# Computing attention scores in the pipeline step that searches them, instead of one step ahead

## The chip, the cores and the metric

The kernel runs on one core of a Trainium2 chip. The metric is the device time of one execution in microseconds, lower is better. A core has five engines with instruction streams of their own: TensorE (matmuls, PE in the profile), VectorE (DVE), ScalarE (ACT), GpSimd (POOL) and SyncE (SP, which issues DMAs). They meet only at semaphores.

## The reference

Four mixing layers and two mixtures of experts work on x of 32 images x 256 tokens x 192 channels. The diff touches one of them, the attention of layer 2, which takes each image as two halves of 128 tokens and 12 heads of 16 channels. For each token it looks up the 8 keys most similar to the query, scores all single keys and pairs of them by a determinant, and mixes the softmax outputs:

```python
sim = k @ q_i
sim = jnp.where(jnp.arange(Tn) <= i, sim, -jnp.inf)
_, top_idx = jax.lax.top_k(sim, M)
...
K = k[idx]
V = v[idx]
gram = jnp.einsum('cnd,cmd->cnm', K, K)
det = jnp.linalg.det(gram)
...
probs = jax.nn.softmax(scores / TEMP)
y_soft = probs @ outs
```

## The kernel before

The attention phase (`dpp_attention_phase`) is a software pipeline written out by hand. There is no scheduler: each engine has a function `body(n, u, i, back, last)` with the order of its work in step i of image n, `steps` calls it for all images, and semaphores hold the engines together. An image has 12 steps (`STEPS`); each handles two heads for 128 query tokens. Steps 0 to 5 see 128 keys, steps 6 to 11 see 256. u is the image's buffer, n's parity. The loop over images is a hardware loop (`Fori`) of 15 rounds with two images each, between image 0 ahead of it and image 31 behind it. `counted(k)` is k + 1, since each of these semaphores starts at 1.

One pair of heads passes through the engines like this, where step i is the one in which VectorE searches it:

- TensorE `score`: the products of queries and keys into the PSUM buffer `s_ps[i % 2]` (4 instructions of fp32, L2618) and the mask added by 2 matmuls (L2620). In the kernel before, body i calls it for step i + 1.
- VectorE, step i: `max` for the 8 largest (L2497), `max_index` for their places (L2502), the index with unusable slots pushed away (L2506).
- TensorE `spread_out`, body i + 1: each index row spread over 128 partitions in four groups (L2634), copied by ScalarE (`copy_spread`, L2182).
- VectorE, step i + 2: the one-hot rows (L2515).
- TensorE `gather`, body i + 3: keys, values and norms by one-hot matmuls (L2651); ScalarE copies them out (L2192 to L2194); GpSimd multiplies the keys (`products`, L2302 to L2308).
- VectorE, step i + 4: the reduction to `dots` (L2524).

Further work hangs on the step number. VectorE does one stage of the previous image's softmax in steps 0, 1 and 3 to 7, the y reductions in steps 8 and 9 (L2480) and own_facts and the residual add in step 11; step 2 has none. ScalarE's body copies first and then waits for VectorE's stage of the same step. TensorE's body i ends, for i from 3 to 10, with `front`, a part of the next image's projections; body 10 also turns the output (`turn_output`, L2589) and body 11 begins with `project` (L2603).

`hold` is a semaphore increment that nobody waits for.

Of the kernel before, what the change touches and what calls it, by code (L numbers as in the profile page):

```python
# [26 lines left out]
def counted(n):  # L27


    return n + 1  # L30
# [86 lines left out]
def hold(eng, held):  # L117

    eng.sem_inc(held, 1)  # L119
# [1847 lines left out]
STEPS = 2 * PAIRS  # L1967
# [28 lines left out]
def dpp_attention_phase(nc, x_res, moments, consts, w):  # L1996

    with ExitStack() as ctx:
# [52 lines left out]
        a_ps = [m.ps(f"a{k}", [P, 512]) for k in range(2)]  # L2051

        names = """weights_in stats_ready moments_ready half_log dve_chain0 rstd_ready const_ready xn_ready a_psum a_sb
            rest_ready mid_ready split_ready square_ready own_ready scores_ready max_chain found_ready
            index_ready b_psum spread_ready onehot_ready gathered kv_ready own_values prod_ready dots_ready
            diff_ready exp_ready denom_ready lnd_ready gap_ready squared det_ready log_ready shifted probs_ready
            alpha_ready pv_ready y_ready yT_psum yT_ready proj_ready x_added
# [2 lines left out]
        S = {name: m.sem(name) for name in names}  # L2060
# [5 lines left out]
        def first_head(i):  # L2066

            return 6 * (i % PAIRS // 3) + i % 3

        def keys_of(t):  # L2070
            return (t + 1) * P
# [28 lines left out]
        def previous(n, u, i, k):  # L2100

            return (n - 1, 1 - u) if i == k and (whole(n) or n > 0) else None
# [5 lines left out]
        def count_of(step):  # L2108
            n, u, i = step
            return n * STEPS + i  # L2110
# [7 lines left out]
        with nc.Block() as block:  # L2118
            @block.sync
            def _(sp):  # L2120
                for dst, src in loads:
                    sp.dma_start(dst, src).then_inc(S["weights_in"], 16)
# [206 lines left out]

            @block.vector  # L2330
            def _(dve):
                for name in ("own_ready index_ready onehot_ready dots_ready diff_ready denom_ready "
                             "gap_ready det_ready shifted alpha_ready y_ready x_added").split():
                    dve.sem_inc(S[name], 1)
                moment_steps(nc, dve, stats, S["stats_ready"], S["moments_ready"], x_res, moments)
# [148 lines left out]
                def add(n, u):  # L2484
                    dve.wait_ge(S["proj_ready"], counted(n + 1))
                    xt = x_res[:, bass.ds(n * 2, 2), :]
                    tt(xt, a_ps[1][:, 0:2 * C].rearrange("p (t c) -> p t c", t=2), xt, ALU.add
                       ).then_inc(S["x_added"], 1)

                def body(n, u, i, back, last):  # L2490
                    if not (isinstance(n, int) and n == B):
                        q, t = count_of((n, u, i)), i // PAIRS
                        nk, h = keys_of(t), first_head(i)
                        dve.wait_ge(S["scores_ready"], counted(q + 1))
                        hold(dve, S["dve_held"])
                        for j in range(2):
                            nc.vector.max(sims[:, u, t, h + 3 * j, :], s_ps[i % 2][:, j * nk:(j + 1) * nk]  # L2497
                                          ).then_inc(S["max_chain"], 1)
                        for j in range(2):
                            dve.wait_ge(S["max_chain"], q * 2 + (j + 1))  # L2500
                            hold(dve, S["dve_held"])
                            nc.vector.max_index(found[:, i % 2, j, :], sims[:, u, t, h + 3 * j, :],  # L2502
                                                s_ps[i % 2][:, j * nk:(j + 1) * nk]).then_inc(S["found_ready"], 1)
                        dve.wait_ge(S["found_ready"], q * 2 + 2)
                        dve.wait_ge(S["b_psum"], counted(q * 4 - 4) if not (isinstance(q, int) and q < 2) else 1)
                        tt(index[:, i % 2, :, :].rearrange("p j a -> p (j a)"),  # L2506
                           found[:, i % 2, :, :].rearrange("p j a -> p (j a)"), absent[:, t, :],
                           ALU.add).then_inc(S["index_ready"], 1)
                    s = back(2)
                    if s:  # L2510
                        q, t = count_of(s), s[2] // PAIRS
                        dve.wait_ge(S["spread_ready"], counted(q * 4 + 4))
                        dve.wait_ge(S["gathered"], counted(q * 2 - 2) if not (isinstance(q, int) and q < 2) else 1)
                        for kt in range(t + 1):
                            ins = nc.vector.tensor_scalar(onehot[:, s[2] % 2, kt, :, :].rearrange("p k t -> p (k t)"),  # L2515
                                                          spread[:, s[2] % 2, :, :].rearrange("p k t -> p (k t)"),
                                                          key_col[:, kt:kt + 1], None, ALU.is_equal)
                        ins.then_inc(S["onehot_ready"], 1)
                    s = back(4)
                    if s:  # L2520
                        q, t = count_of(s), s[2] // PAIRS
                        dve.wait_ge(S["prod_ready"], counted(q + 1))
                        h = t * HEADS + first_head(s[2])
                        nc.vector.tensor_reduce(dots[:, h:h + 4:3, :], prod[:, s[2] % 2, :, :, :], AX.X, ALU.add  # L2524
                                                ).then_inc(S["dots_ready"], 1)
                    for k, do in ((SIMS, sim_stage), (DENOM, denom_stage), (GAP, gap_stage), (DET, det_stage),
                                  (SCORE, score_stage), (ROWS, row_stage), (ALPHA, alpha_stage)):
                        if previous(n, u, i, k):
                            do(*previous(n, u, i, k))
                    for t in range(2):  # L2530
                        if previous(n, u, i, VALUE + t):
                            y_stage(*previous(n, u, i, VALUE + t), t)
                    if previous(n, u, i, PROJECT):
                        add(*previous(n, u, i, PROJECT))
                    nxt = next_image(n, u, last)
                    if nxt and i == OWN:
                        own_facts(*nxt)

                own_facts(0, 0)
                steps(dve, body)  # L2540

            @block.tensor
            def _(pe):
# [63 lines left out]
                def score(n, u, i):  # L2607
                    q, t = count_of((n, u, i)), i // PAIRS
                    nk = keys_of(t)
                    if i == 0:  # L2610
                        pe.wait_ge(S["a_sb"], counted(n * 8 + 5))
                    if not (isinstance(q, int) and q < 2):
                        pe.wait_ge(S["found_ready"], q * 2 - 2)
                    for j in range(2):
                        h = first_head(i) + 3 * j
                        rows = slice(32 * (h % 3), 32 * (h % 3) + 32)
                        o = s_ps[i % 2][:, j * nk:(j + 1) * nk]
                        nc.tensor.matmul(o, qkT[rows, u, h // 3, t * P:(t + 1) * P], qkT[rows, u, 4 + h // 3, 0:nk],  # L2618
                                         start=True, stop=False, skip_group_check=True)
                        ins = nc.tensor.matmul(o[:, nk - P:nk], ident_bf[:, :], mask_bf[:, :], start=False,  # L2620
                                               stop=True, skip_group_check=True)
                    ins.then_inc(S["scores_ready"], 1)
# [34 lines left out]
                def body(n, u, i, back, last):  # L2657
                    if previous(n, u, i, PROJECT):
                        project(*previous(n, u, i, PROJECT))
                    if not (isinstance(n, int) and n == B):  # L2660
                        if i < STEPS - 1:
                            score(n, u, i + 1)
                        elif not last:
                            score(n + 1, 1 - u, 0)
                    s1, s3 = back(1), back(3)
                    for half in range(2):
                        if s1:
                            spread_out(s1, 2 * half)
                            spread_out(s1, 2 * half + 1)
                        if s3:  # L2670
                            gather(s3, half)
                    if previous(n, u, i, OUT):
                        turn_output(*previous(n, u, i, OUT))
                    nxt = next_image(n, u, last)
                    if nxt and FRONT <= i < FRONT + 8:
                        front(*nxt, i - FRONT)

                for k in range(8):
                    front(0, 0, k)
                score(0, 0, 0)  # L2680
                steps(pe, body)
        m.clear()

# [183 lines left out]
```

## Time and profile before

| | |
|---|---|
| median of 3 runs | 6998.81 us (6989.76 to 7008.3) |
| the profiled execution, its own time | 6989.76 us |
| its span, first to last instruction | 6987.8 us |
| TensorE matmuls busy | 5168.5 us, 74% |
| VectorE busy | 4474.2 us, 64% |
| GpSimd busy | 3262.0 us, 47% |
| ScalarE busy | 2730.2 us, 39% |
| granted TensorE clock, mean | 0.782 of full speed |

The profile is that of one execution, taken on the chip. Busy times are sums over instructions, and matmuls are pipelined. In a timeline a row is one or more like instructions in a line: start in us from the span's start, length in us, engine, line of the kernel, operation, output and inputs, count; in brackets the idle time of the engine before it and what ended it. "issue" means that it waited for nothing that the profile shows. The clock is given as a share of full speed, 2.4 GHz; 0.5 is the lower level, 1.2 GHz.

### The profile page before, as it was taken

Reading aid. Unit: us, or ns where it says so; the run is one execution under the profiler, and the core shown is the slowest. Engines: PE = TensorE matmul, PEld = TensorE weight load, DVE = VectorE, ACT = ScalarE, POOL = GpSimd, SP = SyncE. Lnnn points to the kernel's source line nnn. Section 1 sums busy time; section 2 is a strip of 40 time slices with the busy share of each in tenths; the row PEclk is TensorE's granted clock in tenths of the full one; section 3 lists DMA queues with packets and bytes.
Section 4 is the critical chain, followed back from the end, with each engine's and each line's share of the span. In section 5 each row is a group of like instructions: output and inputs, shape, how many; then the busy total and the mean of one; then the engine's idle time right before and its main releaser. Section 6 shows DMA issues by size and latency. Waiting matters only on the chain. (4 is left out here: it accounts for less than half of the span.)

```text
span 6987.8 us, 151163 instructions
## 1 busy us (share of the span) xinstructions
PE 5168.5 (74%) x50932; PEld 3955.1 (57%) x50933; DVE 4474.2 (64%) x9385; ACT 2730.2 (39%) x6866; POOL 3262.0 (47%) x4341
## 2 busy tenths in 40 slices
PE   5777766878888888888888888642990897269990
PEld 2333333756666666666666666441870676269990
DVE  5777775237999999999999989831664333212223
ACT  3333433215555555555555555422220333223330
POOL 1222222116666666666666666616226000454446
PEclk8676767988778777888777777755995997579995
DMA  4000000000000000000000000012222002111113
GB/s 137 7 5 7 5 3 6 0 7 2 2 2 2 2 2 3 2 2 2 2 2 2 3 2 2 2 41 73 75 72 76 0 0 60 48 53 45 45 43 109
DMA packets 103215, 167.29 MB, mean 24 GB/s; under 512 B 17218, under 2 KB 82507, under 8 KB 101556
## 3 DMA queue, kind: packets, MB, share of 16 engines
q1 hardware_dynamic: 68820, 80.83, 3.9%
q0 software_dynamic: 33792, 78.69, 3.6%
q8 instruction: 346, 5.67, 0.3%
q14 instruction: 257, 2.11, 0.1%
HBM read 85.54 MB, written 73.92 MB: 23 GB/s over the span
## 5 line engine op out<-in xcount | busy, mean ns | idle before, releaser
L2302 POOL TENSOR_TENSOR l2a_prod<-l2a_keys 128x64 f32<-128x64 f32 (+1 forms) x2304 | 1149.7, 527 | 785.2 <-ACT l2a_norms L2194 775.5
L2182 ACT CAST l2a_spread<-l2a_b 128x512 bf16<-128x512 f32 x1536 | 835.1, 605 | 421.2 <-PE l2a_b L2634 324.9
L2651 PE MATMUL l2a_g<-l2a_feat,l2a_onehot 128*128 128x33 bf16 x27648 | 871.3, 184 | 17.5 <-DVE l2a_onehot L2515 13.0
L2634 PE MATMUL l2a_b<-l2a_ident_bf,l2a_index 128*128 128x128 bf16 x6144 | 642.3, 259 | 306.9 <-ACT l2a_spread L2182 292.6
L2651 PEld LDWEIGHTS l2a_g<-l2a_feat,l2a_onehot 128*128 128x128 bf16 x27648 | 845.1, 101 | 23.5 <-DVE l2a_onehot L2515 23.5
L2634 PEld LDWEIGHTS l2a_b<-l2a_ident_bf,l2a_index 128*128 128x128 bf16 x6144 | 467.1, 116 | 362.8 <-ACT l2a_spread L2182 343.8
L1734 POOL TENSOR_TENSOR l_hc<-l_hs,l_bc 128x512 f32<-128x512 f32 x192 | 243.1, 1266 | 796.6 <-DVE l_hs L1808 791.9
L2618 PE MATMUL l2a_s<-l2a_qkT 32*128 32x128 f32 (+1 forms) x1536 | 541.5, 438 | 92.5 <-DVE l2a_found L2502 75.9
L2524 DVE TENSOR_REDUCE l2a_dots<-l2a_prod 128x72 f32<-128x1152 f32 x384 | 515.9, 1344 | 101.0 <-POOL l2a_prod L2308 101.0
L1903 PE MATMUL l_y<-l_hc,l_selT 128*96 128x512 f32 x384 | 311.2, 906 | 295.8 <-POOL l_hc L1734 295.7
L2515 DVE TENSOR_SCALAR l2a_onehot<-l2a_spread,l2a_key_col 128x2048 bf16<-128x2048 bf16 x576 | 491.1, 880 | 11.1 <-PE l2a_g L2651 4.1
L440 POOL DMA_INDIRECT rows_in<-l3f_dispatch_xn,l3f_dispatch_at x128 | 122.9, 960 | 646.1 <-ACT l3f_dispatch_xn L416 607.4
L652 POOL TENSOR_TENSOR l3f_w_own<-l3f_w,l3f_w_own 96x1536 fp32r<-96x1536 f32 x72 | 252.9, 3513 | 328.5 <-DVE l3f_w_own L753 328.5
L2618 PEld LDWEIGHTS l2a_s<-l2a_qkT 32*128 32x128 f32 x1536 | 272.3, 220 | 228.7 <-DVE l2a_found L2502 99.7
L695 PE MATMUL l3f_expert_h<-l3f_tT,l3f_w_own 96*128 96x256 f32 x2592 | 336.3, 289 | 8.6 <-POOL l3f_w_own L652 6.7
L2567 PE MATMUL l2a_a<-l2a_tT,l2a_wqk 96*96 96x256 f32 x1024 | 338.3, 489 | 0.7 <-ACT l2a_tT L2151 0.7
L735 ACT ACTIVATE l3f_hT<-l3f_expert_h,l3f_b 128x256 f32<-128x256 f32 x432 | 181.0, 470 | 382.1 <-PE l3f_expert_h L695 382.1
L695 PEld LDWEIGHTS l3f_expert_h<-l3f_tT,l3f_w_own 96*128 96x128 f32 x2592 | 323.0, 192 | 9.2 <-issue 7.1
L759 DVE TENSOR_TENSOR l3f_tT<-l3f_expert_tp,l3f_tT 96x512 fp32r<-96x512 f32 x72 | 49.5, 687 | 424.1 <-ACT l3f_tT L726 424.1
L2308 POOL TENSOR_TENSOR l2a_prod<-l2a_keys,l2a_feat 128x256 f32<-128x256 f32 x384 | 305.4, 795 | 0.0
L1684 ACT ACTIVATE l_dA<-l_drep,l_a_col 128x512 f32<-128x512 f32 x192 | 131.5, 685 | 413.8 <-PE l_drep L1912 408.8
L710 PE MATMUL l3f_expert_y<-l3f_w,l3f_hT 128*128 x1728 | 292.6, 326 | 0.0
(400 smaller groups left out, 11551.7 us busy)
## 6 DMA issues: line engine op xcount, KB each, us to landing
rows_in<-main_zeros SPq DMA_DIRECT2D x1, 13824.0 KB, 59.8
l2f_xg<-rows_in SPq DMA_DIRECT2D x72, 192.0 KB, 2.4
rows_out<-l2f_ys POOLq DMA_DIRECT2D x72, 192.0 KB, 2.4
l3f_xg<-rows_in SPq DMA_DIRECT2D x72, 192.0 KB, 2.4
rows_out<-l3f_ys POOLq DMA_DIRECT2D x72, 192.0 KB, 2.4
l3f_w<-in_l3f_w SPq DMA_DIRECT2D x2, 4608.0 KB, 32.5
l_xT<-in_l_xT SPq DMA_DIRECT2D x16, 384.0 KB, 3.8
main_x_res<-in_x SPq DMA_DIRECT2D x1, 6144.0 KB, 18.3
```

The lines of the kernel that those rows point to most:

```text
L695: ins = nc.tensor.matmul(h_ps[b][:, c % 2, :], w1_own[:, u, wp, h, c * P:(c + 1) * P], tT[:, u, tp_, h, :], start=h == 0 and wp == tp_, st ...
L710: ins = nc.tensor.matmul(y_ps[u][:, t * C:(t + 1) * C], hT[:, u, c, t * P:(t + 1) * P], w2[:, c, bass.ds(e, 1), :].rearrange("p a c -> p ( ...
L1903: nc.tensor.matmul(y_ps[:, :], selT[:, g, :], hc[:, g % 2, :], start=g == 0, stop=g == G - 1).then_inc(hc_used, 1)
L2182: nc.scalar.copy(spread[:, s[2] % 2, 4 * c:4 * c + 4, :], b_ps[c % 2][:, :, :]).then_inc(S["spread_ready"], 1)
L2302: nc.gpsimd.tensor_tensor(made[:, j, at:at + wide * wide, :].rearrange("p (b a) f -> p b a f", b=wide), key[:, lo:lo + wide, :].unsqueeze( ...
L2308: nc.gpsimd.tensor_tensor(made[:, :, 0:8, :], both, feat[:, u, t, h:h + 4:3, 0:HS].unsqueeze(2).broadcast_to([P, 2, SLOTS, HS]), ALU.mult) ...
L2515: ins = nc.vector.tensor_scalar(onehot[:, s[2] % 2, kt, :, :].rearrange("p k t -> p (k t)"), spread[:, s[2] % 2, :, :].rearrange("p k t -> ...
L2524: nc.vector.tensor_reduce(dots[:, h:h + 4:3, :], prod[:, s[2] % 2, :, :, :], AX.X, ALU.add).then_inc(S["dots_ready"], 1)
L2567: ins = nc.tensor.matmul(o[0:HC, j * T:(j + 1) * T], wqk[:, h, 2 * (k - 1) + j, :], tT[0:HC, h, :], start=h == 0, stop=h == 1)
L2618: nc.tensor.matmul(o, qkT[rows, u, h // 3, t * P:(t + 1) * P], qkT[rows, u, 4 + h // 3, 0:nk], start=True, stop=False, skip_group_check=True)
L2634: ins = nc.tensor.matmul(b_ps[c % 2][:, k, :], flat_index[:, at:at + 1].broadcast_to([P, P]), ident_bf[:, :], start=True, stop=True)
L2651: ins = nc.tensor.matmul(g_ps[j][:, a * FEAT:(a + 1) * FEAT], onehot[:, s[2] % 2, kt, j * SLOTS + a, :], feat3[:, s[1], kt, piece, h, :], ...
```

## The change

Score moves from one body to the next on TensorE: body i computes the scores of step i itself, not those of step i + 1, and the call ahead of the loop goes. Before it writes, `score` has to know that the buffer of step i - 2 was searched. Until now it waits for `found_ready`, on which the searches count; now it waits for a new semaphore `searched`, which VectorE's sequencer raises once a step behind the two `max_index`.

```diff
@@ VectorE, body
                             nc.vector.max_index(found[:, i % 2, j, :], sims[:, u, t, h + 3 * j, :],
                                                 s_ps[i % 2][:, j * nk:(j + 1) * nk]).then_inc(S["found_ready"], 1)
+                        dve.sem_inc(S["searched"], 1)
                         dve.wait_ge(S["found_ready"], q * 2 + 2)
@@ TensorE, score
                     if i == 0:
                         pe.wait_ge(S["a_sb"], counted(n * 8 + 5))
-                    if not (isinstance(q, int) and q < 2):
-                        pe.wait_ge(S["found_ready"], q * 2 - 2)
+                    pe.wait_ge(S["searched"], counted(q - 1) if not (isinstance(q, int) and q < 2) else 1)
@@ TensorE, body
                     if not (isinstance(n, int) and n == B):
-                        if i < STEPS - 1:
-                            score(n, u, i + 1)
-                        elif not last:
-                            score(n + 1, 1 - u, 0)
+                        score(n, u, i)
                     s1, s3 = back(1), back(3)
@@ TensorE, ahead of the loop
                 for k in range(8):
                     front(0, 0, k)
-                score(0, 0, 0)
                 steps(pe, body)
```

The new semaphore also joins the list of names and those that VectorE raises to 1 at the start.

## Rows read from the trace of the kernel before

**Rows 1.** Windows: the phase, one image, another; length, busy time (instructions) by engine, clock.
```profile
core 0: us, PE busy (x) PEld busy (x) DVE busy (x) ACT busy (x) POOL busy (x), PEclk, DMA share, GB/s
...
1585.00:4495.00 2910.00, 2444.48 (x37986) 1922.97 (x37984) 2683.90 (x5515) 1621.84 (x4735) 1975.00 (x3246) 0.78 0.01 2
2472.87:2564.06 91.19, 72.47 (x1171) 57.34 (x1167) 85.14 (x176) 50.87 (x149) 61.95 (x103) 0.83 0.01 2
3477.93:3572.76 94.83, 82.31 (x1283) 65.55 (x1280) 82.61 (x174) 53.07 (x158) 63.93 (x107) 0.75 0.01 3
```

**Rows 2.** Waits from 1600 to 4480 us: us in total, times, longest.
```profile
DVE l2a_dots L2524 <- POOL l2a_prod L2308: 96.6, 52, 2.3
...
PE l2a_s L2618 <- DVE l2a_found L2502: 73.5, 52, 4.0
...
DVE l2a_sims L2497 <- PE l2a_s L2620: 3.6, 10, 0.6
```

**Rows 3.** Timeline, TensorE and VectorE around three of the 14 jumps.
```profile
1832.72 0.48 DVE L2497 MAX8 l2a_sims<-l2a_s 128x8 f32<-128x128 f32 x2
...
1834.87 0.79 PE L2618 MATMUL l2a_s<-l2a_qkT 32*128 32x128 f32 x2 [3.21 <-issue]
...
1836.53 0.29 PE L2620 MATMUL l2a_s<-l2a_mask_bf,l2a_ident_bf 128*128 128x128 bf16 x1
...
2381.60 0.49 DVE L2497 MAX8 l2a_sims<-l2a_s 128x8 f32<-128x128 f32 x2
...
2385.68 0.29 PE L2620 MATMUL l2a_s<-l2a_mask_bf,l2a_ident_bf 128*128 128x128 bf16 x1
...
4217.77 0.48 DVE L2497 MAX8 l2a_sims<-l2a_s 128x8 f32<-128x128 f32 x2
...
4219.83 0.79 PE L2618 MATMUL l2a_s<-l2a_qkT 32*128 32x128 f32 x2 [3.19 <-DVE l2a_found L2502]
...
4221.49 0.29 PE L2620 MATMUL l2a_s<-l2a_mask_bf,l2a_ident_bf 128*128 128x128 bf16 x1
```

**Rows 4.** Groups by shape, TensorE, the phase: busy us, mean ns, idle before.
```profile
L2618 PE MATMUL l2a_s<-l2a_qkT 32*128 32x256 f32 x768 | 307.1, 483 | 43.3 <-DVE l2a_found L2502 43.1
L2618 PE MATMUL l2a_s<-l2a_qkT 32*128 32x128 f32 x768 | 234.3, 393 | 49.2 <-DVE l2a_found L2502 32.8 <-issue 16.3
```

**Rows 5.** Timeline, TensorE and VectorE, steps 9 to 11 of one image.
```profile
2459.16 3.13 DVE L2480 TENSOR_REDUCE l2a_y<-l2a_values 128x192 f32<-128x1728 f32 x1
...
2462.54 0.61 PE L2589 MATMUL l2a_a<-main_ident,l2a_y 128*96 128x128 f32 x4 [1.38 <-DVE l2a_y L2480]
...
2467.02 0.75 DVE L2497 MAX8 l2a_sims<-l2a_s 128x8 f32<-128x256 f32 x2
...
2467.58 0.23 PE L2620 MATMUL l2a_s<-l2a_mask_bf,l2a_ident_bf 128*128 128x128 bf16 x1
```

**Rows 6.** Timeline, TensorE and VectorE, step 3 of the next image.
```profile
2492.57 0.48 DVE L2497 MAX8 l2a_sims<-l2a_s 128x8 f32<-128x128 f32 x2
...
2493.96 0.75 DVE L2515 TENSOR_SCALAR l2a_onehot<-l2a_spread,l2a_key_col 128x2048 bf16<-128x2048 bf16 x1
...
2495.39 0.29 PE L2620 MATMUL l2a_s<-l2a_mask_bf,l2a_ident_bf 128*128 128x128 bf16 x1
...
2496.99 1.35 DVE L2524 TENSOR_REDUCE l2a_dots<-l2a_prod 128x72 f32<-128x1152 f32 x1 [2.27 <-POOL l2a_prod L2308]
```

**Rows 7.** Timeline, VectorE, step 1 after the jump at 2381 us.
```profile
2394.17 1.35 DVE L2524 TENSOR_REDUCE l2a_dots<-l2a_prod 128x72 f32<-128x1152 f32 x1 [0.96 <-POOL l2a_prod L2308]
```

**Rows 8.** Timeline, TensorE and VectorE, step 6 of two images.
```profile
2429.67 0.23 PE L2620 MATMUL l2a_s<-l2a_mask_bf,l2a_ident_bf 128*128 128x128 bf16 x1
2429.80 0.76 DVE L2497 MAX8 l2a_sims<-l2a_s 128x8 f32<-128x256 f32 x2 [0.34 <-DVE l2a_det L2432]
...
3069.97 0.76 DVE L2497 MAX8 l2a_sims<-l2a_s 128x8 f32<-128x256 f32 x2 [0.34 <-DVE l2a_det L2432]
...
3071.64 0.29 PE L2620 MATMUL l2a_s<-l2a_mask_bf,l2a_ident_bf 128*128 128x128 bf16 x1
```

**Rows 9.** VectorE's sequencer at L2500: duration in ns, min/median/max.
```profile
L2500 DVEq FUSED_REGOPS  x360: 46/46/64, 1649.5 to 4391.9; - x180
```

More of the change, by code:

```diff
@@ L2053, in dpp_attention_phase @@
         names = """weights_in stats_ready moments_ready half_log dve_chain0 rstd_ready const_ready xn_ready a_psum a_sb
-            rest_ready mid_ready split_ready square_ready own_ready scores_ready max_chain found_ready
+            rest_ready mid_ready split_ready square_ready own_ready scores_ready max_chain searched found_ready
             index_ready b_psum spread_ready onehot_ready gathered kv_ready own_values prod_ready dots_ready
@@ L2331, in _ @@
             def _(dve):
-                for name in ("own_ready index_ready onehot_ready dots_ready diff_ready denom_ready "
+                for name in ("own_ready searched index_ready onehot_ready dots_ready diff_ready denom_ready "
                              "gap_ready det_ready shifted alpha_ready y_ready x_added").split():
```

## The prediction

> **What bounds the kernel now.** I read the windows first, then the waits, then the timeline around single steps. The attention phase is 2910 us of the 6988 us span, and only it is touched. VectorE is busy 2684 us of it (92%), TensorE's matmuls 2444 us, all other engines less; one ordinary image of 12 steps is 91.2 us with VectorE busy 85.1 [rows 1]. So VectorE sets the time, and each microsecond that it stands idle is a microsecond of the kernel. Its whole idle time has one large item, the dots reduction waiting for GpSimd's products, 96.6 us in 52 waits; it waits for scores 3.6 us in all. TensorE, for its part, waits 73.5 us in 52 waits for the searches (`found_ready`), the wait which the diff takes away from `score` [rows 2]. That wait costs VectorE nothing by itself: an engine that is not the bound is standing still in it.
>
> Why does VectorE never wait for scores? TensorE's body i computes the scores of step i+1, so VectorE's step i finds its own scores done one body earlier. The lead of a whole body, some 7.6 us (91.2/12), is the cover that the diff removes.
>
> **The change, part by part.** The new order computes score(i) at the head of body i. TensorE then reaches it when body i-1 has ended, and VectorE's step i cannot start its first `max` before the score's end. Both instants stand in the old trace: the score group that now opens body i (of step i+1) ends where score(i) will end, if body i-1 ends where it ended. I call the start of VectorE's step i minus that end the slack. Where it is negative, VectorE will stall by that much, plus about 0.1 us for the semaphore to arrive, an estimate between nothing and the 0.25 us in which TensorE follows VectorE's y reduction (2462.29 to 2462.54) [rows 5]. I went through the 12 steps of all 32 images. At steps 1, 4, 8, 9 and 10 slack is 1 to 6 us and stays covered. The others:
>
> *A. Step 0 after the loop's jump.* The `Fori` of TensorE spans two images, so 14 times TensorE jumps back between body 11 and body 0. At each of them its matmuls stand still for 3.1 to 3.7 us before the first score, first 3.21, last 3.19; nowhere else is there such a gap before a body. The profile calls five of them "issue" and nine "found", but the search it names had ended before VectorE began its next step at 4217.77, 2 us before TensorE went on [rows 3]. Today the gap falls while VectorE already works on step 0. Afterwards score(0) comes behind it. Slack is 1832.72 - 1836.82 = -4.1 at the first, -4.4 in the middle (2381.60 - 2385.97), 4217.77 - 4221.78 = -4.0 at the last [rows 3]; over the 14 it runs from -2.6 to -8.1 and sums to -59.4. Body 11 gets longer too: it now holds score(11), 256 keys wide, where it held the 128-wide score(0) of the next image. That is 4 matmuls of 483 instead of 393 ns, 0.4 us [rows 4]. 59.4 + 14 x (0.4 + 0.1) = 66.
>
> The Trainium skill, "Runtime: NRT & Kernel Launch", section "Instruction fetch mechanics", says that a taken branch whose target is outside the window already fetched stalls the sequencer until the page has come. By that rule the gap belongs to the jump, which the diff leaves in place, and term A stands whole. Were the gap a wait on the semaphore instead, it would go with the line and the total below would be 46 us less.
>
> *B. Step 11 of the other images.* The chain hangs on VectorE itself: its second y reduction ends at 2462.29, TensorE turns the output, makes the last front, waits for ScalarE's copies, projects, and only then scores; the score ends at 2467.81, VectorE would be ready at 2467.02 [rows 5]. Slack -0.8 there, -0.7 on average; with the wider score 0.4 and 0.1, 1.2 us x 16 = 20. (In the images before a jump this stall is part of A, which is measured at the end of the same body run.)
>
> *C. Step 3, every image.* Step 2 of VectorE has no stage and lasts 3.4 us, TensorE's body 2 has waited for ScalarE, and score(3) would end at 2495.68 against a start at 2492.57: slack -3.1 (19 images) or -2.7 (12). But part of it is idle already: VectorE gets to dots 2.14 us after that start (2494.71) and waits 2.27 us for GpSimd, until 2496.99 (2.0 or 2.3 us in each image, 68.5 in all). Afterwards it gets there at 2495.68 + 0.1 + 2.14 = 2497.9 and waits for nothing [rows 6]. Net 3.0 + 0.1 - 2.2 = 0.85 us x 31 = 26.
>
> *D. Idle that goes.* After a jump VectorE waits 0.96 us for products at step 1 [rows 7], since TensorE was late and it was not. Eleven such waits and two at step 0 sum to 15 us. With VectorE itself later by A, they go: -15.
>
> *E. Steps 5 to 7.* At full clock slack is about nothing (step 6: 2429.80 - 2429.90) [rows 8]; some 0.3 us in 23 images, 7. In eight images TensorE runs at its lower level here and slack is about -2 (3069.97 - 3071.93) [rows 8]; 8 x 2.1 = 17. Step 5 gains 0.4 us by the narrower score in body 5. 24 in all.
>
> *F. Semaphores.* VectorE gets one increment a step in its sequencer. Its sequencer instructions take 40 to 46 ns [rows 9], and this one stands before a wait for the search just issued, so the search hides it: 0, at most 384 x 0.046 = 18 if it is in the open. TensorE's new wait is for searches two steps back and is met whenever it is reached. Nothing is gained from removing the old one: it stood ahead of `spread_out`, which waits for the index, some 0.4 us later in the same VectorE step. What queues behind VectorE's late `max` is all of its step: the index that TensorE's spreading needs, the one-hot rows, dots and the softmax stage that ScalarE waits for in order. So no stall is made up elsewhere; it shifts them all.
>
> *G.* The first image has no earlier image's stages and TensorE is its bound, which does the same work. 0, at most one body, 8 us. No DMA is in the phase.
>
> Sum: 66 + 20 + 26 - 15 + 24 = 121 us, on the profiled execution's 6989.8 (2 us above its span): 7111. The median of the runs shown is 9 us higher, so I give 7120, 1.7% slower.
>
> **Rivals.**
> *1. The gap at the jump was the wait.* If TensorE's 3.3 us came from the removed wait, A shrinks by 46: 7074. For it: nine rows name the search. Against: it was long done, and no other body shows it.
>
> *2. A colder TensorE.* VectorE's stalls give TensorE idle time. An image with the clock at 0.75 takes 94.8 us against 91.2 at 0.83 [rows 1]: TensorE then falls behind. Were most images so, 30 x 3.5 = 105 us would come on top, part of it already in A and E: about 7210. For it: the slacks of -8 lie in such images. Against: TensorE's work grows by nothing, and its long waits (for ScalarE, which waits for VectorE) exist today.
>
> *3. No change.* TensorE runs its bodies earlier, since score(i) no longer waits for the search; the lead so won covers the missing body. It decides if body i-1 ends 3 us earlier at steps 3 and 0. Against: in bodies 0 to 8 TensorE nearly never waits for the search (its waits lie at bodies 9 and 10), so nothing can start earlier. 7000.
>
> *4. Faster.* Spreading, which no longer stands behind a score that waits, starts up to 1.6 us sooner, the gather, ScalarE's copies and GpSimd's products follow, and VectorE's 96.6 us of waiting for products shrinks [rows 2]. It decides if the products of step 3 hang on TensorE's start and not on ScalarE. At best 80 us: 6920. Against: those products hang on ScalarE's copies behind its logarithm of VectorE's denominators.
>
> **How the numbers follow.** Chances: forecast 0.58, rival 1 0.10, rival 2 0.15, no change 0.09, faster 0.08. A measurement of this kernel tells about 0.3% (20 us) from no change. Slower 0.83, same 0.09, faster 0.08. Bounds of the forecast: A with its smallest slack, 14 x 2.6 = 36, B 12, C 12 (if the idle moves with the chain), D -15, E 0 give 45 above 6999, so 7044; A at 66, all bounds of F and the semaphore's delay, some 40, give 7160. The range reaches to rival 2 and leaves out only the last two: 7040 to 7210.
>
> **What would show it.** VectorE's `max` (L2497) should have idle time released by the mask matmul of score (L2620 now), 14 waits of about 3.5 us at step 0, some 31 of about 3 us at step 3, 16 or more of about 1.2 us at step 11: 200 us or so in all. The idle before dots should fall from 97 to under 30 us. VectorE's busy time should stay at 2684 us within 1%. TensorE's idle before the score should keep the 14 gaps and lose the rest. It would be wrong if TensorE's bodies shift earlier relative to VectorE, or if the clock in the phase leaves 0.78 by more than 0.03.

## The result, and the profile after

The changed kernel takes 7126.7 us (median of 4 runs, 7116.3 to 7138.2) against 7000.1 us before (6989.8 to 7008.3): 1.8% slower, ratio 1.0182, 95% interval 1.0161 to 1.0204. The forecast was 7120 in a range of 7040 to 7210. The profiled execution of the changed kernel took 7141.3 us, 15 us above its median, which is to be kept in mind where its waits are added up.

The windows of the 30 images in the loop, first of the kernel before, then of the one after; columns are length, busy us (instructions) of PE, PEld, DVE, ACT and POOL, granted clock:

```profile
1650.07:4399.95 2749.88, 2313.06 (x35784) 1818.79 (x35784) 2549.80 (x5221) 1532.74 (x4470) 1866.11 (x3064) 0.78 0.01 2
```

```profile
1659.73:4552.04 2892.31, 2386.69 (x35763) 1871.42 (x35760) 2524.23 (x5221) 1542.97 (x4470) 1887.91 (x3062) 0.75 0.01 2
```

The loop is 142 us longer while VectorE works 26 us less. So VectorE stands still 168 us more: 368 us after, 200 before. For what, two groups of the page of the kernel after say (L2525 is the dots reduction that was L2524):

```profile
L2525 DVE TENSOR_REDUCE l2a_dots<-l2a_prod 128x72 f32<-128x1152 f32 x384 | 515.5, 1342 | 4.3 <-POOL l2a_prod L2308 4.3
...
L2497 DVE MAX8 l2a_sims<-l2a_s 128x8 f32<-128x128 f32 (+1 forms) x768 | 240.0, 353 | 298.5 <-PE l2a_s L2620 276.5
```

The wait for products, 96.6 us before in the window of [rows 2], is down to 4.3, and the wait for scores, 3.6 before, is up to 276.5, of which 20 lie in the first image. Taking the idle time ahead of `max` step by step from the timeline of images 1 to 31 shows where: 34.6 us in 14 waits at step 0, 98.1 in 31 at step 3, 78.6 in 31 at step 6 (10.4 before), 40.3 in 30 at step 11, and what it was at steps 4, 5 and 7. Steps 1, 2, 8, 9 and 10 have none but one of 0.7 us, at step 2, a step of which the forecast says nothing.

Around a jump of TensorE's loop in the kernel after, TensorE and VectorE in order of time; this answers to [rows 3]:

```profile
2427.26 0.53 DVE L2347 TENSOR_REDUCE l2a_own<-l2a_square 128x24 f32<-128x384 f32 x1
2428.17 0.48 PE L2618 MATMUL l2a_s<-l2a_qkT 32*128 32x128 f32 x2 [3.24 <-issue]
...
2429.46 0.29 PE L2620 MATMUL l2a_s<-l2a_mask_bf,l2a_ident_bf 128*128 128x128 bf16 x1
...
2429.90 0.50 DVE L2497 MAX8 l2a_sims<-l2a_s 128x8 f32<-128x128 f32 x2 [2.11 <-PE l2a_s L2620]
```

The gap of 3.24 us is still there, though `score` no longer waits for `found_ready`, and now VectorE, done at 2427.79, waits behind it. Step 3 of another image, beside [rows 6]:

```profile
2546.96 0.29 PE L2620 MATMUL l2a_s<-l2a_mask_bf,l2a_ident_bf 128*128 128x128 bf16 x1
...
2547.40 0.50 DVE L2497 MAX8 l2a_sims<-l2a_s 128x8 f32<-128x128 f32 x2 [3.19 <-PE l2a_s L2620]
...
2549.48 1.35 DVE L2525 TENSOR_REDUCE l2a_dots<-l2a_prod 128x72 f32<-128x1152 f32 x1
```

3.19 us ahead of `max`, and no idle before dots any more. Step 11, beside [rows 5]:

```profile
2612.71 0.69 PE L2618 MATMUL l2a_s<-l2a_qkT 32*128 32x256 f32 x2
...
2614.12 0.23 PE L2620 MATMUL l2a_s<-l2a_mask_bf,l2a_ident_bf 128*128 128x128 bf16 x1
...
2614.50 0.76 DVE L2497 MAX8 l2a_sims<-l2a_s 128x8 f32<-128x256 f32 x2 [1.60 <-PE l2a_s L2620]
```

And step 6, where the stall was forecast at 0.3 us in most images and is 2.7 [rows 8], in one image:

```profile
2567.17 1.09 PE L2634 MATMUL l2a_b<-l2a_ident_bf,l2a_index 128*128 128x128 bf16 x8 [2.65 <-ACT l2a_spread L2182]
2568.05 0.89 PE L2651 MATMUL l2a_g<-l2a_feat,l2a_onehot 128*128 128x33 bf16 x24
2568.78 3.71 PE L2568 MATMUL l2a_a<-l2a_tT,l2a_wqk 96*96 96x256 f32 x8
2572.42 1.22 PE L2618 MATMUL l2a_s<-l2a_qkT 32*128 32x256 f32 x2
...
2574.93 0.29 PE L2620 MATMUL l2a_s<-l2a_mask_bf,l2a_ident_bf 128*128 128x128 bf16 x1
...
2575.37 0.76 DVE L2497 MAX8 l2a_sims<-l2a_s 128x8 f32<-128x256 f32 x2 [2.72 <-PE l2a_s L2620]
```

TensorE stands 2.65 us for ScalarE and then does the rest of body 5 and score(6) at 1.2 GHz. The same stretch in the kernel before, in an image where the wait is 0.21 us:

```profile
2423.99 1.09 PE L2634 MATMUL l2a_b<-l2a_ident_bf,l2a_index 128*128 128x128 bf16 x8 [0.21 <-ACT l2a_spread L2182]
...
2425.60 2.73 PE L2567 MATMUL l2a_a<-l2a_tT,l2a_wqk 96*96 96x256 f32 x8
2428.26 0.69 PE L2618 MATMUL l2a_s<-l2a_qkT 32*128 32x256 f32 x2
```

The projections take 3.71 instead of 2.73 us, a pair of score matmuls 1.22 instead of 0.69. The windows of both stretches give the clock, 0.73 before and 0.50 after. These two images do not stand for all. In the 30 images of the loop TensorE's wait in body 5 is 0.2 us in 20 and 2.3 to 2.9 in 10 before; after, it is 1.06 us in 17, 2.5 to 2.8 in 12 and 3.1 in one. The commoner form after is this one:

```profile
2755.92 0.79 PE L2618 MATMUL l2a_s<-l2a_qkT 32*128 32x128 f32 x2
...
2760.46 1.09 PE L2634 MATMUL l2a_b<-l2a_ident_bf,l2a_index 128*128 128x128 bf16 x8 [1.06 <-ACT l2a_spread L2182]
...
2762.07 3.71 PE L2568 MATMUL l2a_a<-l2a_tT,l2a_wqk 96*96 96x256 f32 x8
2765.71 1.22 PE L2618 MATMUL l2a_s<-l2a_qkT 32*128 32x256 f32 x2
...
2768.66 0.76 DVE L2497 MAX8 l2a_sims<-l2a_s 128x8 f32<-128x256 f32 x2 [2.72 <-PE l2a_s L2620]
```

Here body 5 is slow from its first scores on (0.79 us a pair, against 0.48 at full clock), ahead of the wait. What all but one image have in common are the projections: 3.7 us in 29 of 30 after, in 4 of 30 before.

### The profile page after: what moved, and what is told of

The parts are those of the page before. It is cut to its first block and busy times, and to the rows that moved or that the text cites. A ratio compares the mean times of both kernels' runs of the same rounds, so it can differ in the third digit from the quotient of the medians.

```text
span 7139.7 us, 151565 instructions
## 1 busy us (share of the span) xinstructions
PE 5247.7 (74%) x50932; PEld 4010.8 (56%) x50933; DVE 4446.2 (62%) x9385; ACT 2741.4 (38%) x6866; POOL 3282.9 (46%) x4341
## 5 line engine op out<-in xcount | busy, mean ns | idle before, releaser
L2302 POOL TENSOR_TENSOR l2a_prod<-l2a_keys 128x64 f32<-128x64 f32 (+1 forms) x2304 | 1167.5, 536 | 857.9 <-ACT l2a_norms L2194 850.8
L2618 PE MATMUL l2a_s<-l2a_qkT 32*128 32x128 f32 (+1 forms) x1536 | 558.1, 451 | 47.5 <-issue 47.5
L2525 DVE TENSOR_REDUCE l2a_dots<-l2a_prod 128x72 f32<-128x1152 f32 x384 | 515.5, 1342 | 4.3 <-POOL l2a_prod L2308 4.3
L2497 DVE MAX8 l2a_sims<-l2a_s 128x8 f32<-128x128 f32 (+1 forms) x768 | 240.0, 353 | 298.5 <-PE l2a_s L2620 276.5
L2568 PE MATMUL l2a_a<-l2a_tT,l2a_wqk 96*96 96x256 f32 x1024 | 371.9, 528 | 0.7 <-ACT l2a_tT L2151 0.7
```

What stands on the lines that cost most here:

```text
L2302: nc.gpsimd.tensor_tensor(made[:, j, at:at + wide * wide, :].rearrange("p (b a) f -> p b a f", b=wide), key[:, lo:lo + wide, :].unsqueeze( ...
L2568: ins = nc.tensor.matmul(o[0:HC, j * T:(j + 1) * T], wqk[:, h, 2 * (k - 1) + j, :], tT[0:HC, h, :], start=h == 0, stop=h == 1)
```

## The experiments

Eleven kernels ran, each timed beside the kernel before on the same chip: 6996.2 us beside place_only, after_long, before_long and lead_all4, 6997.1 beside lead3, lead6, lead0_11 and mid3, 7002.0 beside front_mid, denlate and mid3_denlate.

**place_only.** The two halves of the diff apart: the new place of `score`, with the old wait and no new semaphore.

```diff
-                    pe.wait_ge(S["searched"], counted(q - 1) if not (isinstance(q, int) and q < 2) else 1)
+                    if not (isinstance(q, int) and q < 2):
+                        pe.wait_ge(S["found_ready"], q * 2 - 2)
```

> The changed order (scores of step i in body i) with the old wait of score on found_ready and without the new semaphore. Theory (the lost lead costs the time, the semaphore nothing): as the changed kernel, about 7125 us, within 15 us. Rival (the vector sequencer's extra increment, 384 x 0.046 us, or the new wait costs part of it): 10 to 20 us faster than the changed kernel, 7105 to 7115. Rival on the gap: if TensorE's 3 us of stillness at the jump came from the wait on found_ready, it would be in this kernel and not in the changed one; theory: the same 14 gaps of 3 to 4 us in both.

7121.5 us, ratio 1.0172 (1.0152 to 1.0192), against the changed kernel's 1.0182 (1.0161 to 1.0204): no difference that can be told. VectorE waits 277.8 us for scores (276.5 in the changed kernel), and TensorE's gaps are unchanged:

```profile
PE l2a_s L2618 <- issue: 46.4, 14, 3.8
```

The place costs all of it that the times can tell. The traces do show a cost of the semaphore. The group of `max_index`'s first part, in the changed kernel and in place_only:

```profile
L2502 DVE MATCH_VALUE_LOAD l2a_found<-l2a_sims,l2a_s 128x8 f32 x768 | 60.0, 78 | 14.1 <-DVE l2a_sims L2497 10.6 <-issue 3.5
```

```profile
L2502 DVE MATCH_VALUE_LOAD l2a_found<-l2a_sims,l2a_s 128x8 f32 x768 | 59.4, 77 | 0.0
```

The idle of 14.1 us is there in the three kernels with `searched` (the changed kernel, after_long, front_mid) and in none of the ten others. It lies at four fixed places of two images: steps 0 and 9 of the even ones, steps 3 and 7 of the odd ones, 0.17 to 0.33 us each, whether `max` had waited or not. So it comes with the increment; by what mechanism, no run shows, and the medians, 5 us apart, do not resolve it. The other half alone, the old place with the new semaphore, was not tried: in the trace VectorE's sequencer raises `searched` 0.3 to 0.65 us before the second `max_index` has ended, so in the old order `score` could write a buffer that is still being read.

**after_long and before_long.** TensorE's loop alone is written out longer; 5 rounds of 6 images.

```diff
-            with eng.Fori(0, B // 2 - 1) as it:
-                image(it * 2 + 1, 1)
-                image(it * 2 + 2, 0)
+            per = (B - 2) // rounds
+            with eng.Fori(0, rounds) as it:
+                for k in range(per):
+                    image(it * per + (k + 1), 1 - k % 2)
...
-                steps(pe, body)
+                steps(pe, body, rounds=5)
```

> The changed kernel with TensorE's loop over images taking 6 images in a round instead of 2, so 4 jumps back instead of 14; the work and its order are the same. Theory (the gap belongs to the jump, and VectorE now stands behind it): 10 of the 14 waits at step 0 go. They last 2.0 to 3.0 us each, so 25 us faster than the changed kernel, 7100 us, with 4 gaps left before score at the head of an image. Rival (the gap is a wait on another engine, or the waits at step 0 come from TensorE being late anyway): 14 waits remain and the time stays at 7127.

> The kernel before, with the same longer TensorE loop, 4 jumps instead of 14. Theory (the lead of one body hides the gap): less than 10 us faster, 6990 to 7000 us; only part of the 11 us of idle before dots at step 1 can go. Rival (the gap costs time in both orders): 25 to 35 us faster, about 6970.

after_long: 7115.9 us, ratio 1.0172 (1.0158 to 1.0186). The trace does what was expected:

```profile
PE l2a_s L2619 <- issue: 15.1, 4, 3.8
```

4 gaps are left, and VectorE's waits at step 0 fall from 34.6 us in 14 to 12.0 in 4. The median is 11 us below the changed kernel and level with place_only, where 25 were expected (the two profiled executions are 25 apart); the intervals overlap, so the gain in time is not settled. before_long has 4 gaps too, of 3.1 to 4.0 us, and takes 7001.6 us, ratio 1.0009 (1.0000 to 1.0019), no faster. So the gap belongs to the jump (it goes with the jumps and not with the semaphore), and with the lead it costs nothing that these times can tell.

**lead3, lead6, lead0_11 and lead_all4.** On place_only, the lead of one body is given back to some steps:

```diff
-                        score(n, u, i)
+                        if i not in LEAD:
+                            score(n, u, i)
+                        if i + 1 in LEAD:
+                            score(n, u, i + 1)
+                        elif i == STEPS - 1 and 0 in LEAD and not last:
+                            score(n + 1, 1 - u, 0)
```

> As place_only, but the scores of steps 0, 3, 6 and 11 are computed one body ahead again; the other eight stay in their own body. Theory (the loss is made at these four steps and nowhere else): as the kernel before, 6995 to 7010 us, VectorE waiting under 20 us for scores and 60 to 95 us for products at step 3 again. Rival (TensorE is late throughout, and a stall removed in one place comes back in the next): 7050 us or more, with waits for scores at steps 1, 2, 5 or 7.

> As place_only (7121 us), but body 2 computes the scores of step 3 too, one body ahead. Theory: VectorE's 31 waits of 3.2 us for scores at step 3 go (98 us), and its 31 waits of 2.2 us for products at the same step come back (68 us), so 25 to 30 us faster, 7092 to 7096 us. Rival (the two idle times are independent): the whole 98 us, 7025 us. Rival (TensorE late throughout): nothing, 7120 us, with the waits moved to steps 2 or 4.

> As place_only (7121 us), but body 5 computes the scores of step 6 too. At step 6 VectorE waits 64 to 79 us in 31 waits where my sum had 24 for steps 5 to 7. Theory (its own stall, of TensorE at its lower clock level after a wait for ScalarE): the waits at step 6 fall to the 10 us of the kernel before and the time by about 55 us, to 7066, if nothing is late behind it. Rival (the stall is a passing-on of lateness from steps 3 to 5): it appears again at step 7, time 7100 us or more.

> As place_only (7121 us), but bodies 10 and 11 compute the scores of steps 11 and 0 one body ahead. Theory: the waits at step 0 after a jump (35 to 41 us) and at step 11 (40 to 51 us) go, up to 15 us of waits for products come back at steps 0 and 1, and 60 to 75 us come off: about 7053 us. Rival (TensorE's stillness at the jump costs the same anyway): only step 11's part, 7080 us.

| kernel | us | expected | ratio (95%) |
|---|---|---|---|
| lead3 | 7092.2 | 7092 to 7096 | 1.0143 (1.0126 to 1.0160) |
| lead6 | 7069.3 | 7066 | 1.0108 (1.0089 to 1.0127) |
| lead0_11 | 7053.7 | 7053 | 1.0076 (1.0064 to 1.0088) |
| lead_all4 | 7010.3 | 6995 to 7010 | 1.0018 (1.0009 to 1.0028) |

Each step's part can be had by itself. lead3 shows both halves of term C, VectorE's waits from 1600 to 4600 us:

```profile
DVE l2a_sims L2497 <- PE l2a_s L2622: 167.5, 91, 4.8
DVE l2a_dots L2524 <- POOL l2a_prod L2308: 71.2, 32, 2.3
```

The 98 us for scores at step 3 are gone and 71 us for products are back, net 29 us in time. In lead6 the idle at step 6 is 10.4 us again, with 5 us more than in place_only at step 7. In lead0_11 the waits at steps 0 and 11 are gone, and 16.3 us in 10 waits appear at step 1. Alone the three come to 29 + 52 + 68 = 149 us and together to 111, so they are not additive. lead_all4 is 0.2% above the kernel before and waits 37.7 us for scores, where under 20 were expected: 16.3 in the first image and 9 more than before at step 7. All but some 14 us of the loss is made at these four steps.

**front_mid.** On the changed kernel, TensorE's projections in bodies 4 and 5 move from the end to between the halves.

```diff
                         if s3:
                             gather(s3, half)
+                        if half == 0 and i in (4, 5) and next_image(n, u, last):
+                            front(*next_image(n, u, last), i - FRONT)
...
-                    if nxt and FRONT <= i < FRONT + 8:
+                    if nxt and FRONT <= i < FRONT + 8 and i not in (4, 5):
```

> The changed kernel with one thing moved: in bodies 4 and 5 TensorE makes its part of the next image's projections between the two halves, where it stands still for ScalarE, and not at the end, where the next body's scores queue behind it. At step 6 VectorE waits 2.7 us in most images for a score that stands behind 3.7 us of projections, made at 1.2 GHz after that wait. Theory (the tail of body 5 is what makes step 6 late): the 79 us of idle at step 6 fall to 10 to 20 and the time from 7127 to 7060 to 7075, as in the run that gives step 6 its lead back. Rival (the lower clock alone, wherever the work lies, or ScalarE's lateness): the stall stays above 40 us, 7100 us or more.

7097.9 us, ratio 1.0142 (1.0126 to 1.0157): 29 us faster than the changed kernel, half of what was expected. The idle at step 6 fell from 78.6 to 21.9 us, as the theory has it, but at step 5 it rose from 10.5 to 19.3 and at step 7 from 8.3 to 46.9. The three sum to 9 us less, so the waits do not explain the gain: in the loop of the two profiles VectorE's idle time is 11 us less and its busy time 35 us less. The edit also raised the clock in step 5 from 0.54 to 0.80 and lowered it in step 7 from 1.00 to 0.84, so it does not tell the place of the projections from their clock. What it shows is that the stall at step 6 falls when they no longer stand at the end of body 5, and that most of it comes back at step 7, which lead6 did not do (13.1 us there). Neither theory alone.

**mid3, denlate and mid3_denlate.** These are on the kernel before and ask what its own largest idle time, at step 3, hangs on. mid3:

```diff
@@ TensorE, body
-                        if i < STEPS - 1:
+                        if i == 2:
+                            pass
+                        elif i < STEPS - 1:
                             score(n, u, i + 1)
...
                         if s3:
                             gather(s3, half)
+                        if half == 0 and i == 1 and not (isinstance(n, int) and n == B):
+                            score(n, u, 3)
```

denlate:

```diff
@@ ScalarE, body
-                    for k, do in ((SIMS, differences), (DENOM, denominators), (GAP, gaps), (DET, logs),
+                    for k, do in ((SIMS, differences), (DENOM + 1, denominators), (GAP, gaps), (DET, logs),
```

> The kernel before with one change: the scores of step 3 are computed two bodies ahead, in the middle of body 1, where TensorE stands still for some 4.7 us until ScalarE has copied, instead of at the head of body 2, where they stand ahead of the gather on whose products VectorE waits at step 3. Theory (the 2.0 to 2.3 us of idle at step 3 hang on TensorE's body 2, 1.95 us of which are scores): the 70 us of waits for products at step 3 fall to under 20 and the time by 40 to 55 us, to about 6950, faster than both kernels. Rival (they hang on ScalarE, which copies late behind its logarithm): no change, 6996 us.

> mid3 (6995 us, where the 69 us of waits for products at step 3 did not move), and ScalarE takes the logarithm of VectorE's denominators one body later, behind the copies of body 2 instead of before them. In mid3 TensorE came to the second half of body 2 earlier but stood 2.2 us for those copies. Theory (scores on TensorE and the logarithm on ScalarE are two covers of the same wait, and either holds it alone): with both gone TensorE starts that half 1.5 us earlier, the waits for products at step 3 fall to 15 to 30 us, and the time by 30 to 50 us, to about 6955, faster than both kernels. Rival (something third holds it, as the gather of the step before): 6995 us.

> The kernel before with only ScalarE's logarithm of the denominators one body later. TensorE waits there 0.78 us for ScalarE's copies, then does its scores already ahead of them. Theory of two covers: only those 0.8 us x 31 = 25 us at most come off, 6972 us or more, with 40 to 50 us of waits for products left at step 3. Rival (ScalarE alone held it): as the run with both edits.

mid3: 6995.0 us, ratio 1.0001 (0.9991 to 1.0012). My expectation fell. TensorE is done with the first half of body 2 earlier and then stands for ScalarE's copies, which come behind the logarithm:

```profile
2491.88 1.51 PE L2651 MATMUL l2a_g<-l2a_feat,l2a_onehot 128*128 128x33 bf16 x48
...
2493.64 0.92 ACT L2211 ACTIVATE l2a_denom<-l2a_denom 128x864 f32<-128x864 f32 x1 [0.57 <-DVE l2a_denom L2378]
...
2495.61 0.93 PE L2634 MATMUL l2a_b<-l2a_ident_bf,l2a_index 128*128 128x128 bf16 x8 [2.22 <-ACT l2a_spread L2182]
```

denlate: 6961.4 us, ratio 0.9953 (0.9939 to 0.9966); products at step 3 waited for 17.2 us instead of 68.5. mid3_denlate: 6918.7 us, ratio 0.9886 (0.9871 to 0.9901), 1.1% faster than the kernel before and 2.9% faster than the changed one. No wait for products is left at step 3; what VectorE still waits for them, 1600 to 4400 us, is

```profile
DVE l2a_dots L2524 <- POOL l2a_prod L2308: 30.7, 20, 2.3
```

The two edits gain 2 and 41 us apart and 83 together. Both expectations missed: denlate was to take off 25 us at most and leave 40 to 50 us of waits, mid3_denlate was to come to about 6955. So the theory that either cover holds the wait alone is wrong for ScalarE's: with its logarithm behind the copies three quarters of the wait go, and TensorE's scores hold only the rest.

That the gain is larger than the waits (68.5 us) needs care. The profiled executions are 71 us apart, since the one of the kernel before ran 12 us below its median of 7002.0. In their loops VectorE stands still 65 us less in mid3_denlate and works 2 us less, so the waits account for it. denlate's loop has 55 us less idle but 22 us more busy time; of the 35 us between the loops of denlate and mid3_denlate 10 are idle time and 24 are VectorE's own work, which varies from kernel to kernel (below). That two covers are worth more together than apart is thus shown in time, but only a small part of it is waiting. In the window of step 3's stretch TensorE also runs at a higher clock, first the kernel before, then this one:

```profile
2484.00:2496.00 12.00, 11.22 (x185) 9.62 (x186) 10.37 (x24) 8.73 (x25) 8.58 (x16) 0.50 0.00 1
```

```profile
2464.00:2476.00 12.00, 10.47 (x212) 9.46 (x212) 11.57 (x31) 10.36 (x26) 9.54 (x17) 0.72 0.01 3
```

## Why the prediction was right, and where it was off

The mechanism was right: VectorE is the bound, its lead of a body was the cover, and the slack read from the old trace says which steps lose it. The total was right by more than it deserved: term E was 46 us too small, and term A, 17 too large, and VectorE's busy time, which fell by 26 us that nobody forecast, made up for it. That is luck. In the profiles, images 1 to 31, with the first image's 1.2 us more:

| term | forecast | measured |
|---|---|---|
| A, step 0 after a jump, with step 11 before it | 66 | 34.6 + 13.9 = 49 |
| B, step 11 elsewhere | 20 | 26 |
| C, step 3 | 26 | 98.1 - 68.5 = 30 |
| D, waits for products at steps 0 and 1 | -15 | -15 |
| E, steps 5 to 7 | 24 | 97.4 - 27.9 = 70 |
| F, semaphores | 0, at most 18 | 13 (idle ahead of `max_index`) |
| G, first image | 0 | 1 |
| not foreseen: VectorE busy less | 0 | -26 |
| not foreseen: other idle | 0 | -3 |
| sum | 121 | 145 |

Between the medians it is 127 us; the profiled pair is 152 apart, of which 145 lie in the phase and the rest ahead of and behind it.

**A** was too large by 17 us. Two of its fourteen slacks, -8.1 and -7.9, hold 9 of them: the other twelve average -3.6. In those two images TensorE had fallen behind while the lead left it free to. Behind VectorE's own steps it did not: the waits at step 0 are 2.0 to 3.0 us in all 14 rounds. The other 8 us, 0.6 a jump, are not traced. The gap of 3 us itself is the jump's. The Trainium skill, "Runtime: NRT & Kernel Launch", section "Instruction fetch mechanics", has a taken branch stall until the page of its target is fetched, where that target lies outside the two pages in reach. TensorE's traces agree, with 14 gaps for 14 jumps, 4 for 4, and no change when the semaphore behind the line changed; VectorE's own jump shows no such gap (0.2 us of idle ahead of `max` at step 0 in all of the kernel before). That the time is spent in fetching, no run here shows. "Nowhere else is there such a gap" was not quite so: one of 3.98 us, at 4462.67 us in the last image, is a wait that did end with a search.

**C and D** hit. C is worth a look for the way it was priced: the stall of 3.2 us, less the idle time that lay further on in the same step. lead3 shows both sides of it.

**E is the step that failed.** The forecast took slack from bodies that ran at the old clock, 23 images late by 0.3 us and only eight by about 2. In the new order TensorE makes the projections of body 5 and score(6) at 1.2 GHz in 29 of 30 images, where it was 4 of 30. Over the 30 images of the loop the mean of the granted clock in step 5 is 0.54 after and 0.71 before. So 29 of 31 images are late by 2.4 to 2.7 us. Of the two left, one has projections of 3.1 us and a stall of 0.9, and the last image has no projections at all and a stall of 0.3. lead6 shows that this is 52 us and a matter of the lead.

Why the clock is low there stays open. Part of what changed is clear: with 128 keys instead of 256 at the head of body 5 TensorE comes 0.86 us sooner to its wait for ScalarE, and the wait of 0.20 us becomes one of 1.06. But that wait does not set the size. In place_only it is 1.05 or 1.06 us in 19 images; in 12 of them the projections take 3.71 us and VectorE stalls 2.7 us, in the other 7 they take 2.8 and it stalls 0.6 to 0.7, as here:

```profile
1786.54 0.79 PE L2618 MATMUL l2a_s<-l2a_qkT 32*128 32x128 f32 x2
...
1791.07 1.09 PE L2634 MATMUL l2a_b<-l2a_ident_bf,l2a_index 128*128 128x128 bf16 x8 [1.05 <-ACT l2a_spread L2182]
...
1792.68 2.80 PE L2567 MATMUL l2a_a<-l2a_tT,l2a_wqk 96*96 96x256 f32 x8
1795.41 0.69 PE L2618 MATMUL l2a_s<-l2a_qkT 32*128 32x256 f32 x2
...
1797.20 0.76 DVE L2497 MAX8 l2a_sims<-l2a_s 128x8 f32<-128x256 f32 x2 [0.66 <-PE l2a_s L2620]
```

The same wait and the same start at the lower level, and two sizes of the stall: they go with the clock of the projections. And in lead6 the clock in step 5 is 0.57 and the stall gone all the same. The cover decides whether there is a stall, the clock its size.

**F** was put at nothing. The increment is hidden at most places, but not at the four where it comes with idle time ahead of `max_index`: 13 us in these images. In the medians it cannot be told from nothing.

**The signs.** Two of those named as proof of error stand at the edge: the clock in the phase went from 0.78 to 0.75, and VectorE's busy time fell by 1.0%.

**Rival 1** (the gap was the wait) is refuted by the changed kernel and place_only. **Rival 2** (a colder TensorE) happened in small: 0.75 against 0.78 in the loop, and term E is where it was felt. **Rivals 3 and 4** fell: at steps 2, 4, 5 and 7, where VectorE waits little for scores, TensorE's bodies start at most 0.4 us earlier against VectorE's step than they did, and the products that VectorE gained on were paid for by its own stalls. Yet the idea in rival 4, that the waits for products can be had, was a good one: ScalarE's order gives most of it, and ScalarE's and TensorE's together all of it at step 3, as denlate and mid3_denlate show.

**Not foreseen**: VectorE's busy time fell by 26 us in the loop. Two groups fell by more than that, `gap` (L2393, 73.1 to 50.9 us) and the index (L2506, now L2507, 155.5 to 138.6), and others rose. Both write and read small tiles while GpSimd makes products, and both vary in length from one image to the next. Whether GpSimd's work lies beside them less often was not tested. The size matters for reading every experiment here: in one profile each, the same VectorE instructions of the loop take 2549.8 us before, 2524.2 after, 2515.5 in place_only, 2489.5 in front_mid, 2571.9 in denlate and 2547.6 in mid3_denlate.

## What to carry to other kernels

When work is moved later in one engine's order, look in the old trace at the consumer's start less the producer's end in the new place, for each phase of the loop: the steps with negative slack are the loss, less idle time that the consumer has further on in the same step. Then ask whether the producer will run at the clock it had, since a slack measured at one level does not hold at the other. Look at all images before you let one pair of timelines explain a stall. And where a wait stays after one cause is removed, look who ends it now; when you count what was won, set the consumer's idle time and its busy time beside the total, since both move.

## What the runs showed of the hardware

- TensorE's matmuls stood still for 3.1 to 4.0 us at each jump back of its hardware loop, 14 times with 14 jumps and 4 times with 4. VectorE showed no such gap at its own jump; at 2381 us its instructions follow each other without one.
- The order of the work moves TensorE's clock at single steps: in step 2 the mean granted clock over 30 images is 0.60 before, 0.50 after, 0.78 in mid3, 0.74 in denlate and 0.97 in mid3_denlate. TensorE's mean stand within body 1 is, in the same order, 2.7, 3.2, 1.7, 2.6 and 1.7 us, within body 2 1.35, 0.97, 2.65, 0 and 0. Neither puts the clocks in order by itself.
- One more increment a step in VectorE's sequencer came with 0.17 to 0.33 us of idle at four fixed places of two images, 14.1 us in all, and with none elsewhere.
- The profile named `found_ready` as the releaser of nine of the 14 gaps; the gap was the jump's in all of them.
